# Mamba's entry rearranged: one group's combine on GpSimd, two normalisations on ScalarE, relu on VectorE, z(2) and z(3) after dt, the first two drives on GpSimd

## The diff under test

The parts are these.
- GpSimd combines the last group of four tiles (both feed-forward rounds) by two products and two sums, instead of VectorE.
- Groups 0 and 1 of Mamba's layer norm are normalised by ScalarE (scale and bias from VectorE's `rates`); groups 2 and 3 remain with VectorE.
- The relu of dt moves from ScalarE to VectorE, and the sum of rounding correction and relu from VectorE to GpSimd.
- z(2) and z(3) are projected after dt(3) and the turning of b and c; ScalarE applies silu to them there, and all four Exp come after that.
- Step 0's drive is multiplied by GpSimd (as step 1's is already); the first dtu turn uses banks 6 and 7 and comes after the first two decays.
- Of the last sums of softplus, those of groups 2 and 3 move behind scans 0 and 2.

```diff
--- before.py
+++ after.py
@@ -45,7 +45,7 @@
 
 def turned_drive(m):
 
-    return m % 2 == 0
+    return m % 2 == 0 and m > 0
 
 
 def pool_weighs(m):
@@ -166,7 +166,9 @@
 
         sp_exp = [dtu[:, :, bass.ts(g, GW)] for g in range(NG)]
         sp_relu = [dt[:, :, GB * g:GB * (g + 1), :] for g in range(NG)]
-        sp_ln = [(state_lo, drive_lo)[g // 2][:, g % 2, :].rearrange("p (h n) -> p h n", h=NH) for g in range(NG)]
+        sp_ln = [state_lo[:, g, :].rearrange("p (h n) -> p h n", h=NH) for g in range(2)]
+        sp_ln += [dtu_turned[:, GT * g:GT * (g + 1), :].rearrange("p t d -> p (t d)").rearrange("p (h n) -> p h n", h=NH)
+                  for g in range(2, NG)]
         sp_tmp = [sg[:], act[:]] + [read[:, i, :].rearrange("p (h n) -> p h n", h=NH) for i in range(2)]
         gated = aT[:, 0:NH * GW].rearrange("p (t d) -> p t d", t=GT)
         yg = down_w[:].rearrange("p e i d -> p (e i d)")[:, NT * P:NT * P + NH * GW].rearrange("p (h n) -> p h n", h=NH)
@@ -246,6 +248,11 @@
         dtx_taken = sem("dtx_taken")
         exp_ready = sem("exp_ready")
         sp_ready = sem("sp_ready")
+        rounded_ready = sem("rounded_ready")
+        relu_ready = sem("relu_ready")
+        relu_whole = sem("relu_whole")
+        pool_sum = sem("pool_sum")
+        x_combined = sem("x_combined")
         dt_ready = sem("dt_ready")
         dtu_first = sem("dtu_first")
         dtu_ready = sem("dtu_ready")
@@ -353,7 +360,10 @@
                         sp.dma_start(dst[:, GT * g:GT * (g + 1), :], y_view[g, k]).then_inc(y_back[g], 16)
             out_view = out.rearrange("(t p) d -> p t d", p=P)
             for g in range(NG):
-                sp.wait_ge(x_ready, NG + g + 1)
+                if g < NG - 1:
+                    sp.wait_ge(x_ready, NG - 1 + g + 1)
+                else:
+                    sp.wait_ge(x_combined, 2)
                 sp.dma_start(out_view[:, GT * g:GT * (g + 1), :], x[:, GT * g:GT * (g + 1), :]).then_inc(out_sent, 16)
             sp.wait_ge(out_sent, 16 * NG)
 
@@ -361,6 +371,7 @@
         Z_BANK = [2, 2, 6, 6]
         DT_BANK = [2, 4, 2, 4]
         MAMBA_LOADS = 16 * 8
+        RATES_0 = NG
         CONSTS = 9
 
 
@@ -416,7 +427,27 @@
                     if i >= SCATTER_LAG:
                         scatter(i - SCATTER_LAG)
 
+            def combine_last(r):
+
+                now = slice(GT * (NG - 1), NT)
+                pool.wait_ge(y_back[NG - 1], 16 * TOPK * (r + 1))
+                pool.wait_ge(x_halved, r + 1)
+                for k, src in ((0, normed), (1, x0)):
+                    g.tensor_tensor(src[:, now, :], src[:, now, :], w[:, k, now].unsqueeze(2).to_broadcast([P, GT, D]),
+                                    ALU.mult).then_inc(pool_sum, 1)
+                pool.wait_ge(pool_sum, 3 * r + 2)
+                g.tensor_tensor(normed[:, now, :], normed[:, now, :], x0[:, now, :], ALU.add).then_inc(pool_sum, 1)
+                pool.wait_ge(pool_sum, 3 * r + 3)
+                g.tensor_tensor(x[:, now, :], x[:, now, :], normed[:, now, :], ALU.add).then_inc(x_combined, 1)
+
             gather_and_scatter(0)
+            combine_last(0)
+
+            for q in range(NG):
+                pool.wait_ge(rounded_ready, q + 1)
+                pool.wait_ge(relu_ready, q + 1)
+                g.tensor_tensor(sp_relu[q], sp_tmp[q].rearrange("p h (b l) -> p h b l", l=L), sp_relu[q], ALU.add)\
+                    .then_inc(relu_whole, 1)
 
             def dtu_of(q):
                 pool.wait_ge(dt_ready, q + 1)
@@ -449,7 +480,6 @@
                                 c_row[:, k % C_ROWS, :].unsqueeze(1).to_broadcast([P, NH, GW]), ALU.mult)\
                     .then_inc(pool_read_done, 1)
 
-            pool.wait_ge(dt_ready, NG)
             for m in range(-3, MS):
                 if m >= 0 and pool_weighs(m):
                     weigh(m)
@@ -458,6 +488,7 @@
                 if m >= 0 and m % NS == 2 and m // NS + 1 < NG:
                     dtu_of(m // NS + 1)
             gather_and_scatter(1)
+            combine_last(1)
 
 
         @block.scalar
@@ -490,7 +521,7 @@
                     turned_out(k2, g, tT, ln_cols[:, 2:3], ln_cols[:, 3:4])
 
                 def x0_out(g):
-                    eng.wait_ge(rates_ready, NG * r + g + 1)
+                    eng.wait_ge(rates_ready, (NG + 2) * r + g + 1)
                     for j in range(GT * g, GT * (g + 1)):
                         ins = s.activation(x0[:, j, :], x[:, j, :], ACT.Identity, bias=centre[:, j:j + 1],
                                            scale=rstd[:, 0, j:j + 1])
@@ -573,10 +604,7 @@
             def dt_out(g):
                 eng.wait_ge(dtx_ready, g + 1)
                 for h in range(NH):
-                    s.activation(sp_exp[g][:, h, :], bank[:, DT_BANK[g] + h, :], ACT.Abs, bias=cols[:, 2, h:h + 1])
-                for h in range(NH):
-                    ins = s.activation(sp_relu[g][:, h], bank[:, DT_BANK[g] + h, :].rearrange("p (b l) -> p b l", l=L),
-                                       ACT.Relu, bias=cols[:, 2, h:h + 1])
+                    ins = s.activation(sp_exp[g][:, h, :], bank[:, DT_BANK[g] + h, :], ACT.Abs, bias=cols[:, 2, h:h + 1])
                 ins.then_inc(dtx_taken, 1)
 
             def exp_of(g):
@@ -586,18 +614,27 @@
             def turned_3(g):
                 turned_out(MAMBA_LN, g, aT, 1.0, 0.0)
 
+            def normed_out(g):
+                eng.wait_ge(rates_ready, RATES_0 + g + 1)
+                for j in range(GT * g, GT * (g + 1)):
+                    ins = s.activation(normed[:, j, :], x[:, j, :], ACT.Identity, bias=centre[:, j:j + 1],
+                                       scale=rstd[:, 0, j:j + 1])
+                ins.then_inc(normed_ready, 1)
+
             std_of(MAMBA_LN, 0)
+            normed_out(0)
             std_of(MAMBA_LN, 1)
             turned_3(0)
+            normed_out(1)
             std_of(MAMBA_LN, 2)
+            std_of(MAMBA_LN, 3)
             turned_3(1)
-            std_of(MAMBA_LN, 3)
             eng.wait_ge(mamba_in, MAMBA_LOADS)
             begin_conv(0)
+            turned_3(2)
             begin_conv(1)
-            turned_3(2)
+            turned_3(3)
             silu_z(0)
-            turned_3(3)
             silu_u(0)
             begin_conv(2)
             x_dbl_out(0)
@@ -610,25 +647,24 @@
             dt_out(1)
             x_dbl_out(2)
             silu_u(3)
-            silu_z(2)
             dt_out(2)
             x_dbl_out(3)
+            for h in range(NH):
+                ins = s.activation(skip_w[:, h, :], ident[:], ACT.Copy, scale=cols[:, 1, h:h + 1])
+            ins.then_inc(skip_ready, 1)
+            dt_out(3)
+            eng.wait_ge(bct_ready, 1)
+            s.activation(bc_turned.rearrange("p t n -> p (t n)"), bank[:, 0, :], ACT.Copy).then_inc(bct_taken, 1)
+            silu_z(2)
             silu_z(3)
             s.activation(a_col[:], a_col[:], ACT.Exp).then_inc(act_step, 1)
-            for g in range(NG - 1):
+            for g in range(NG):
                 exp_of(g)
-            dt_out(3)
-            exp_of(3)
             eng.wait_ge(act_step, 1)
             s.activation(a_col[:], a_col[:], ACT.Copy, scale=-1.0).then_inc(act_step, 1)
             for g in range(NG):
                 eng.wait_ge(exp_ready, g + 1)
                 s.activation(sp_ln[g], sp_exp[g], ACT.Ln, bias=1.0).then_inc(sp_ready, 1)
-            eng.wait_ge(bct_ready, 1)
-            s.activation(bc_turned.rearrange("p t n -> p (t n)"), bank[:, 0, :], ACT.Copy).then_inc(bct_taken, 1)
-            for h in range(NH):
-                ins = s.activation(skip_w[:, h, :], ident[:], ACT.Copy, scale=cols[:, 1, h:h + 1])
-            ins.then_inc(skip_ready, 1)
             s.preload_act_table(ACT.Exp)
 
             def dtu_out(q, half, src):
@@ -659,6 +695,8 @@
                         eng.wait_ge(scan_done, m - 1)
                     out_v = slot_bank[m % 2].rearrange("p h (b l) -> p h b l", l=L)
                 c, n = m // NS, m % NS
+                if n == 0:
+                    eng.wait_ge(dt_ready, c + 1)
                 s.activation(out_v[:, :, :, 1:L], dt[:, :, bass.ts(c, GB), 1:L], ACT.Exp, scale=a_col[:, n:n + 1])\
                     .then_inc(decay_ready, 1)
 
@@ -666,8 +704,6 @@
                 eng.wait_ge(gated_turned, NH * c + h + 1)
                 s.activation(yg[:, h, :], bank[:, 7, :], ACT.Copy).then_inc(yg_ready, 1)
 
-            for half in range(2):
-                dtu_out(0, half, bank[:, half, :])
             eng.wait_ge(bct_taken, 1)
             eng.wait_ge(act_step, 2)
             eng.wait_ge(zero_ready, 1)
@@ -675,6 +711,10 @@
                 if turned_drive(m):
                     scale_rows(m)
                 decay_of(m)
+                if m == 1:
+                    for half in range(2):
+                        dtu_out(0, half, bank[:, 6 + half, :])
+                    eng.wait_ge(zero_ready, 2)
                 if m >= NS and m % NS in (6, 7):
```

(66 more changed lines are left out.)

## The computation

```python
def macaron(x):                                    # x: (8, 256, 128) float32
    x = x + 0.5 * ffn(layernorm(x))
    x = x + mamba(layernorm(x))
    x = x + 0.5 * ffn(layernorm(x))
    return x

def ffn(x):                                        # attention stand-in + mixture of experts, 8 experts, top 2
    h = x + layer_norm(x, ln1_g, ln1_b) @ attn_w.T
    t = layer_norm(h, ln2_g, ln2_b).reshape(-1, 128)           # 2048 tokens
    top_vals, top_idx = top_k(t @ gate_w.T, 2)
    rw = softmax(top_vals)
    out[t] = sum over the two experts e of rw * (silu(t @ gate_proj[e].T) * (t @ up_proj[e].T)) @ down_proj[e].T
    return h + out

def mamba(x):                                      # 256 channels, 16 states, 256 steps per sequence
    u, z = split(x @ W_in, 2)
    u = silu(causal_conv(u, conv_w, 4 taps) + conv_b)
    dt_lr, b, c = split(u @ W_x, [64, 80])
    dt = softplus(dt_lr @ W_dt + b_dt)
    a = -exp(A_log)
    for t in range(256):
        h = exp(dt[t] * a) * h + (dt[t] * u[t]) * b[t]
        y[t] = sum over states of h * c[t] + D * u[t]
    return (y * silu(z)) @ W_out
```

## The kernel as it stood

| | |
|---|---|
| time, median of 3 runs | 648.87 us (648.48 to 650.45) |
| the profiled execution: time, span | 646.67 us, 644.8 us |
| TensorE matmul busy | 475.0 us (74% of the span) |
| VectorE busy | 434.9 us (67%) |
| ScalarE busy | 346.5 us (54%) |
| GpSimd busy | 318.7 us (49%) |
| the chain that ended last, by engine | PE 60%, DVE 25%, ACT 6%, issue 5%, DMA 3%, POOL 1% |

### Its profile

How to read it: one execution, slowest core, us unless ns; L and a number is a source line. 1 busy time by engine, 2 the same in 40 slices (tenths; PEclk the granted TensorE clock), 3 DMA queues, 4 the chain that set the end, 5 groups by cost and what they waited for, 6 DMA issues and landing times.

```text
span 644.8 us, 10660 instructions
## 1 busy us (share of the span) xinstructions
PE 475.0 (74%) x3350; PEld 412.0 (64%) x3350; DVE 434.9 (67%) x916; ACT 346.5 (54%) x588; POOL 318.7 (49%) x239
## 2 busy tenths in 40 slices
PE   3713999999817932987787897897670399999970
PEld 3612999999803422765565675775570299999970
DVE  6676344444369557899998999996768634444435
ACT  4602566666306797567666667762450266666620
POOL 1003677776400001987887887774000367677730
PEclk9755999999958975789998889888565599999995
DMA  8700111112040060332232232300740011111207
GB/s 308 250 5 13 42 49 48 44 50 45 11 131 0 14 129 22 77 95 91 82 98 83 80 96 87 94 22 0 290 167 1 17 43 50 38 49 51 43 12 195
DMA packets 33893, 48.66 MB, mean 75 GB/s; under 512 B 5612, under 2 KB 22321, under 8 KB 33072
## 3 DMA queue, kind: packets, MB, share of 16 engines
q1 hardware_dynamic: 28848, 38.66, 19.5%
q0 software_dynamic: 4992, 9.32, 5.6%
HBM read 40.36 MB, written 8.52 MB: 76 GB/s over the span
## 4 chain that ended last, share of the span: by engine, by line
PE 60%; DVE 25%; ACT 6%; issue 5%; DMA 3%; POOL 1%; DVEq 0%; SPq 0%; POOLq 0%; ACTq 0%
PE bank L753 22%; PE bank L764 11%; PE bank L912 7%; PE bank L880 5%; PE bank L887 4%; ACT up_w L647 3%; DVE hid L1231 3%; DVE x L1161 3%; DVE stats L982 2%; PE bank L898 2%; DVE normed L993 2%; PE bank L722 1%; PE bank L931 1%; DVE dtu L1099 1%; PE bank L743 1%
## 5 line engine op out<-in xcount | busy, mean ns | idle before, releaser
L397 POOL DMA_INDIRECT rows<-t_rows,source x78 | 82.0, 1052 | 157.6 <-DVE dest L1118 120.2
L1125 DVE TENSOR_TENSOR actT<-bank,sg 128x512 f32<-128x512 f32 x78 | 53.9, 692 | 122.7 <-PE bank L753 121.5
L437 POOL TENSOR_TENSOR x<-dtu,normed 128x1024 f32<-128x1024 f32 x32 | 75.8, 2367 | 75.4 <-DVEq L1202 75.4
L753 PE MATMUL bank<-tT,x 128*128 128x128 f32 x832 | 103.9, 280 | 0.0
L753 PEld LDWEIGHTS bank<-tT,x 128*128 128x128 f32 x832 | 100.0, 197 | 0.0
L405 POOL DMA_INDIRECT y_rows<-y_row,dest x78 | 78.1, 1001 | 41.2 <-DVE y_row L1140 21.4
L764 PE MATMUL bank<-down_w,actT 128*128 x624 | 82.6, 275 | 0.1
L526 ACT ACTIVATE sg<-bank 128x512 f32<-128x512 f32 x78 | 46.5, 597 | 63.1 <-PE bank L753 63.1
L764 PEld LDWEIGHTS bank<-down_w,actT 128*128 128x128 f32 x624 | 75.8, 192 | 0.4 <-issue 0.4
L534 ACT ACTIVATE x<-gate_w 128x512 f32 x52 | 32.8, 630 | 63.6 <-DVE dest L1118 44.3
L662 ACT ACTIVATE bank<-dt,a_col 128x1020 f32<-128x1020 f32 x32 | 35.6, 1113 | 52.9 <-DVE hid L1231 28.4
(11 more groups left out here) (168 smaller groups left out, 942.9 us busy)
## 6 DMA issues: line engine op xcount, KB each, us to landing
normed<-bc_rows SPq DMA_DIRECT2D x32, 256.0 KB, 3.2
c_row<-bc_rows SPq DMA_DIRECT2D x32, 256.0 KB, 3.2
gate_w<-in_gate_w SPq DMA_DIRECT2D x2, 2048.0 KB, 8.9
up_w<-in_up_w SPq DMA_DIRECT2D x2, 2048.0 KB, 13.3
down_w<-in_down_w SPq DMA_DIRECT2D x2, 2048.0 KB, 17.8
t_rows<-normed SPq DMA_DIRECT2D x2, 1024.0 KB, 5.3
normed<-y_rows SPq DMA_DIRECT2D x8, 256.0 KB, 4.4
x<-y_rows SPq DMA_DIRECT2D x8, 256.0 KB, 4.9
```

The source lines that it names most:

```text
L397: g.indirect_dma_start(out=rows[:, b, :], out_offset=None, in_=t_rows, in_offset=bass.IndirectOffsetOnAxis(ap=source[:, n:n + 1], axis=0), ...
L437: g.tensor_tensor(drive[k % 2].rearrange("p (h t) -> p h t", h=NH), dtu[:, :, bass.ts(c, GW)], b_row[:, k % B_ROWS, :].unsqueeze(1).to_bro ...
L753: ins = t.matmul(bank[:, 2 * k + m % 2, bass.ts(i, P)], w_now[n % W_RING][:, k, bass.ts(i, P)], tile[:, n % TILES, :], start=True, stop=True)
L1125: v.tensor_tensor(actT[:, m % 2, :], bank[:, 2 + m % 2, :], sg[:, m % 2, :], ALU.mult).then_inc(mul_done, 1)
```

## On the chip

Run time went up by 1.7%.

The kernel with the change took 661.98 us (median of 4 runs, 657.54 to 662.13), the kernel before 649.66 us beside it: ratio 1.0174, 95% interval 1.0126 to 1.0221, about 12 us slower. The profiled execution took 662.08 us.

What follows compares the result with a forecast made beforehand. Three stretches were taken as touched: the way into Mamba to the first scan, the first scans, and the last combine. First scan unchanged, +0.7 among scans and +0.4 at the end were summed as about +0.8: 649.6 us, range 646.3 to 652.0.

Steps and rivals of the forecast that it cites:

- nothing at the first scan: Softplus to first scan: dtu(0) ready near 246.5, but GpSimd's fourth add and drive keep the scan near 254.9 us.
- two late sums: Among the scans: two deferred softplus adds, 1.22 us each, fall where VectorE has little idle time, +0.7 us.
- +0.4 at the end: Last combine: GpSimd starts when rows land, about 637.3, needs about 5, ends 642.4 against 642.05 us.
- the overlap: Into Mamba and softplus: work given to GpSimd shortens VectorE's; GpSimd's operations priced about 1.2 or 2.37 us.
- GpSimd's four operations would be done by about 192.5 us: Into Mamba, last group's combine: four GpSimd operations of about 1.2 us each finish before VectorE asks.
- x's first projection: Into Mamba: only about 1.5 us earlier, as ScalarE inherits eight small activations and TensorE still makes z(0) first.
- Exp would come 5 us later: After dt(3): z(2) and z(3) follow it, z ends near 235.5; table load and first Exp 5 us later than 231.61.
- VectorE's softplus chain would shrink: Softplus: four adds of 1.23 us go to GpSimd, two final adds behind scans; dtu(0) near 246.5 against 248.27 us.

Runs made afterwards that it cites:

- all three parts undone: Changed kernel with combine and corrections' sum back on VectorE, z(2) and z(3) back between the dt projections: 652.46 us median, ratio 1.0043 to the kernel before.

## Review

### Why the prediction was wrong

The prediction was 649.6 us (+0.8), in a range of 646.3 to 652.0; measured were 661.98 us, about 12 us more than before. Its terms, nothing at the first scan, +0.7 for two late sums and +0.4 at the end, add up to 1.1 us and not to 0.8, which changes little.

**The main cause** is that VectorE and GpSimd hold each other up where VectorE reads two tensors from SBUF (or runs `tensor_scalar` from SBUF to SBUF) while GpSimd works on SBUF operands. The change put GpSimd's products and sums beside VectorE's combine, softplus and last combine, and there VectorE's instructions, alone or in groups of four, took 2.5 to 4.3 times as long. This is shown by adding, to the kernel before, seven GpSimd products that nobody reads: +6.35 us, ratio 1.0125 (1.0086 to 1.0163). Taking GpSimd's combine and sums off the changed kernel together gave back 6.2 us of the 12.3 (655.82 us). **The second cause** is the new place of z(2) and z(3): with it alone undone the kernel took 655.79 us, 6.2 us less; undone on top of the GpSimd parts it gave 3.4 us (655.82 to 652.46), though the intervals of these two overlap a little. By the traces, with TensorE at its higher clock, it is 3.6 us from the first combine to Exp (55.60 to 52.03 us).

**The step that failed** is the overlap: the prediction gave GpSimd's operations a time of their own and put what they cost VectorE at nothing. Point by point:

- GpSimd's four operations would be done by about 192.5 us, before VectorE asks, and x's first projection (the one that feeds dt, b and c) would come 1.5 us earlier: wrong. The rows landed at 190.65 us, and from then to 195.42 GpSimd's four operations stretched four VectorE instructions of the third group's combine from 1.14 to 4.90 us. x's first projection came 28.8 us after the first combine instead of 25.8. TensorE's clock rose later as well: its mean grant from 200 to 230 us was 0.85, against 1.00 before. With the combine back on VectorE the projection came after 24.8 us: a gain of 1 us. How much the stall costs depends on the execution: in the trace of the kernel with only the sum of rounding correction and relu put back on VectorE, GpSimd's combine began 1.3 us earlier, counted from the first combine, VectorE lost 3.0 us, the clock was at 1.00 and the projection came after 25.3 us. That the late clock follows from the stall is likely but not shown: the second projection of u took 1.98 us in all four traces in which VectorE is not held up there, and 3.58 to 3.78 us in three of the four in which it is.
- Exp would come 5 us later, since z(2) and z(3) stand behind dt(3): the term was right. With the combine on VectorE, Exp began 4.8 us later than before, relative to the first combine. In the profiled execution of the whole change it was 10.5 us, the rest being the stalled combine and the lower clock behind it; in the one with only that sum put back on VectorE, where GpSimd also combines, it was 5.4. What I had not counted is that z(2) and z(3) now lie bare on the path: in a trace where the clock had fallen they took 3.78 us each instead of 1.99, and softplus began 3.9 us later.
- VectorE's softplus chain would shrink by the four sums given to GpSimd: wrong by the same step. I priced VectorE's instructions at 1.23 us and GpSimd's at 2.37 us, both as measured with the other engine idle or on other operands. Two subtractions took 3.25 and the dtu product 3.13 us. By my terms the way from softplus's first VectorE instruction to the first scan was some 17 us (254.9 less 237.7); it took 22.28, as long as the 22.26 before. The saving of 5 us was eaten whole.
- The last combine would end 0.4 us later, since GpSimd can start late only: too small. From the first instruction of the last combine to the end it took 15.47 us instead of 12.46. GpSimd's rows landed 5.6 us after their issue (644.96 to 650.54), not the 4.5 that I took, so that GpSimd alone, counted from the first instruction of the last combine, ended 1.3 us later than VectorE had before. Beside it VectorE was held up again (four instructions in 4.74 us instead of 1.14) and ended at 655.61, with GpSimd at 655.45. So the two last stores, which moved their data in two bursts of about 1.1 us with a pause of more than 1 us between them before, now ran in one burst of about 2.0 us. Of the 3.0 us, 1.5 lie ahead of the end of the last combine instruction and 1.5 behind it, of which the longer burst explains 0.9.
- The two late sums among the scans would cost 0.7 us: about right by the traces, first scan to last combine took 377.9 us against 377.4. No run undoes them alone.

In the trace, three terms were too small by 5.5 us at Exp (10.5 instead of 5), 5.1 in softplus and 2.6 at the end, 13.2 together; with the 1.1 us that the terms forecast, 0.2 less for the late sums, and the 1.0 us ahead of the first combine that is the 15.1 us by which the span grew.

The rows that could have warned me stood in the trace before: wherever GpSimd's products ran beside VectorE at full speed, among the scans, VectorE had one operand in PSUM (`bank`):

```profile
257.14 2.26 DVE L1231 TENSOR_TENSOR_SCAN hid<-bank,x 128x1024 f32<-128x1024 f32 x1
257.37 2.35 POOL L447 TENSOR_TENSOR up_w<-hid,c_row 128x1024 f32<-128x1024 f32 x1 [2.63 <-DVE hid L1231]
```

I took GpSimd's price from there, and VectorE's 1.23 us from a stretch in which GpSimd was idle, as prices that hold anywhere. The Trainium skill says on the page "SBUF — State Buffer", in the section "Who interferes with whom", that a VectorE instruction with two SBUF inputs contends with a GpSimd instruction that reads SBUF, and that one with at most one SBUF input outside the 2-port modes does not. The traces agree with both halves: 3.25 against 1.23 us for the subtraction of two SBUF tensors, and 2.28 us beside GpSimd's 2.37 for the scan with one operand in PSUM. The Trainium skill's section "SBUF: two separate sides" on that page calls it an exclusive lock held for a whole instruction. The four instructions of 4.90 us, each about as long as one of GpSimd's, fit that. The Trainium skill also says there, under "Who interferes with whom", that GpSimd work that only writes SBUF is harmless, which no run here shows.

What stays open: some 3 us of median remain with all three parts undone (its shortest execution, 648.54 us, is near the 647.90 of the kernel before). GpSimd's two first drives still hold up VectorE's fourth correction there by 3.9 us, and no run undoes that. Executions of every variant spread more than those of the kernel before. Four traces show TensorE's lower clock on the path, three in u's second projection and one in z; for the other slow executions it is only argued from their lower mean clock, and why the clock differs between executions is not shown.

### What to carry to other kernels

Before moving elementwise work from VectorE to an idle GpSimd, list what VectorE does in that stretch: if it reads two tensors from SBUF, or runs `tensor_scalar` from SBUF to SBUF, the two engines take turns, and the move can cost VectorE the very time that it was to save (here softplus to the first scan stayed at 22.3 us with four sums of 1.23 us moved away). VectorE's work that reads one of its two operands from PSUM ran beside it at full speed here (2.28 us for a scan). A price of an instruction holds only for the neighbours that it had when it was measured, and work that was filler between other work (here z's projections) has a price only once it stands alone on the path.

### What the runs showed of the hardware that I had not expected

- The stall is inside the instruction: it shows as a longer busy time of VectorE (0.29 to about 1.2 us for a `scalar_tensor_tensor` of 128x128, 1.23 to 3.25 us for a `tensor_tensor` of 128x1024), not as a wait, so the views of waits name nobody.
- `tensor_scalar` with a single tensor, from SBUF to SBUF, is held up too: 1.12 to 3.61 us for four of 128x128 and 0.69 to 2.27 us for one of 128x1024.
- GpSimd pays as well: its sums of 128x1024 took 2.73 to 3.26 us instead of 2.35, and two drives took 5.96 us instead of 4.63.
- The statistics of the layer norm, which read one tensor from SBUF, were not stretched: four took 0.86 us with GpSimd's product beside them, in the trace of the changed kernel with the sum of correction and relu put back on VectorE, and 0.84 to 0.88 us with GpSimd idle.
